# Local attention beside routed experts: exponentials turned on VectorE, sums taken with the weighted values

### Which function is being tuned?

```python
xn = layernorm(x)
# attention
q, k, v = split_heads(xn @ qkv_w.T)                 # 32 heads of 8
attn = einsum('bhnd,bhmd->bhnm', q, k) * 8 ** -0.5
attn = where(m != 0, attn * m, -inf)                # m: i-8 <= j < i+8, weight (8 - |i-j|/2) / 8
s = (softmax(attn) @ v) @ proj_w.T + proj_b
# experts: one expert for each token by the largest logit
xs = xn * sigmoid(max(xn @ router_w))
y = (silu(xs @ gate_w[e]) * (xs @ up_w[e])) @ down_w[e]
y = y + silu(xn @ shared_gate_w) * (xn @ shared_up_w) @ shared_down_w
out = x + s * silu(y)
```

### What does the change do?

The exponentials are no longer transposed by TensorE and copied by ScalarE. VectorE transposes them in blocks of 32x32, in two instructions of 16 blocks a step; the order of the strips is changed so that each such block lands in place, with a half of the keys (32 of 64) of four heads on the partitions. The weighted values are then two accumulating matmuls for each of four groups, against values of all four heads of a partition group with a column of ones beside them (132 columns), and the sums of the exponentials come out of PSUM with them. ScalarE copies the four diagonal blocks of the weighted values to SBUF, and VectorE multiplies them by the inverse sums in one instruction. The loads of the values become four a step, of 128 rows of 256 bytes each, from a padded copy in DRAM. The weighted values are formed one step earlier, and `psM` has four banks for three.

```diff
-MB = 3
+MB = 4
-LAST = U + 3
+LAST = U + 2
...
-    if n >= 5 and n % 2 == 1 and (n - 5) // 2 < T:
-        found.append(("pr", (n - 5) // 2))
+    if n >= 4 and n % 2 == 0 and (n - 4) // 2 < T:
+        found.append(("pr", (n - 4) // 2))
...
 # SyncE, spread_v(n)
-                for i in range(2):
-                    lo, hi, at = key_rows(n, i)
-                    sp.dma_start(VB[n % 2][at:at + hi - lo, i, :], v_dram[lo:hi, :]).then_inc(x_v[n % 2], 16)
+                at = first_key(n)
+                for h in range(HS):
+                    sp.dma_start(VB[n % 2][QB * h:QB * h + QB, :, :, h, 1:1 + VQ].rearrange("p i k c -> p (i k) c"),
+                                 v_dram[at:at + P, h * VQ:(h + 1) * VQ].rearrange("(a p) c -> p a c", p=QB)).then_inc(x_v[n % 2], 16)
...
 # ScalarE, in step n + 2
-            def pt_out(n):
-                act.wait_ge(a_T, n + 1)
-                if n >= 2:
-                    act.wait_ge(a_PV, n - 1)
-                copy(PTs[n % 2][:, :, :], psT[:, :, :].rearrange("p b (g c) -> p (b g) c", c=P)).then_inc(a_PT, 1)
+            def o_out(n):
+                act.wait_ge(a_rec, n + 1)
+                if n >= 1:
+                    act.wait_ge(a_nrm, n)
+                v = psV[:, :, 1:1 + 2 * HS * VW].rearrange("p j (i c) -> p j i c", c=VW)
+                o = Or[:, :, :, :, :].rearrange("p j i s d -> p j (i s) d")
+                for h in range(HS):
+                    rows = slice(QB * h, QB * h + QB)
+                    last = copy(o[rows], v[rows, :, :, HD * h:HD * h + HD])
+                last.then_inc(a_O, 1)
...
 # VectorE
-            def total(n):
+            def flipped(n):
                 dve.wait_ge(a_exp, n + 1)
-                reduce(sm[:, :], Sx[n % 3][:, :, 0:KW], AX, ALU.add).then_inc(a_sum, 1)
-                dve.wait_ge(a_sum, n + 1)
-                nc.vector.reciprocal(rs[n % 2][:, :, :, :], sm[:, :].rearrange("p (j r i) -> p j i r", j=KC, r=HS)).then_inc(a_rec, 1)
+                if n >= 2:
+                    dve.wait_ge(a_PV, n - 1)
+                for k in range(2):
+                    last = nc.vector.transpose(PTs[n % 2][:, k, :, :, :].rearrange("p j i (r q) -> p (j i r) q", q=QB),
+                                               Sx[n % 3][:, :, k * QB:(k + 1) * QB])
+                last.then_inc(a_PT, 1)
+
+            def invert(n):
+                dve.wait_ge(a_PV, n + 1)
+                for j in range(KC):
+                    sums = psV[:, j, j:j + 2 * HS * VW].rearrange("p (i c) -> p i c", c=VW)[:, :, VC * j]
+                    ins = nc.vector.reciprocal(rs[n % 2][:, j, :, :].rearrange("p i s -> p (i s)"), sums)
+                ins.then_inc(a_rec, 1)
 
             def divide(n):
-                dve.wait_ge(a_PV, n + 1)
                 dve.wait_ge(a_rec, n + 1)
+                dve.wait_ge(a_O, n + 1)
                 if n >= 1:
                     dve.wait_ge(a_OT, n)
-                ...
-                for h in range(HS):
-                    rows = slice(QB * h, QB * h + QB)
-                    last = tt(o[rows], v[rows, :, :, HD * h:HD * h + HD],
-                              inverse[rows].unsqueeze(3).broadcast_to([QB, KC, 8, HD]), ALU.mult)
-                last.then_inc(a_nrm, 1)
+                inverse = rs[n % 2][:, :, :, :].rearrange("p j i s -> p (j i s)").unsqueeze(2).broadcast_to([P, 2 * G, HD])
+                tt(O[:, :, :, :, :].rearrange("p j i s d -> p (j i s) d"), Or[:, :, :, :, :].rearrange("p j i s d -> p (j i s) d"),
+                   inverse, ALU.mult).then_inc(a_nrm, 1)
...
+            dve.wait_ge(s_zero, 2)
+            for v in VB:
+                for h in range(HS):
+                    for c in (0, 2 * VW - 1):
+                        ins = nc.vector.memset(v[QB * h:QB * h + QB, :, :, h, c:c + 1], 1.0)
+            ins.then_inc(s_one, 1)
...
-                if 0 <= n - 2 < U:
-                    total(n - 2)
+                if 0 <= n - 1 < U:
+                    flipped(n - 1)
                 for i in pair_at(n, 1)[:1]:
                     gate(i)
                     gated(i)
-                if 0 <= n - 3 < U:
-                    divide(n - 3)
-                    turned(n - 3)
+                if 0 <= n - 2 < U:
+                    invert(n - 2)
...
                 for job in jobs_of(n):
                     if job[0] in ("sg", "su"):
                         shared(*job)
+                if 0 <= n - 2 < U:
+                    divide(n - 2)
+                    turned(n - 2)
...
 # TensorE
-            def turn(n):
-                pe.wait_ge(a_exp, n + 1)
-                if n >= 1:
-                    pe.wait_ge(a_PT, n)
-                for g in range(G):
-                    last = flip(psT[:, g // 4, g % 4 * P:(g % 4 + 1) * P],
-                                Sx[n % 3][:, 2 * g:2 * g + 2, :].rearrange("p i k -> p (i k)"), ident)
-                last.then_inc(a_T, 1)
...
             def weighted(n):
                 pe.wait_ge(a_PT, n + 1)
-                pe.wait_ge(x_v[n % 2], 32 * (n // 2 + 1))
+                pe.wait_ge(x_v[n % 2], 16 * HS * (n // 2 + 1))
...
-                    pe.wait_ge(a_nrm, n)
-                for g in range(G):
-                    rows = psV[:, :].rearrange("p (j i r c) -> p j i r c", j=KC, i=2, c=VC)
-                    last = mm(rows[:, g // HS, :, g % HS, :], PTs[n % 2][:, g, :], VB[n % 2][:, :, g * VC:(g + 1) * VC], start=True, stop=True)
+                    pe.wait_ge(a_O, n)
+                for j in range(KC):
+                    for i in range(2):
+                        at = j + i * HS * VW
+                        for k in range(2):
+                            last = mm(psV[:, j, at:at + HS * VW], PTs[n % 2][:, k, j, i, :],
+                                      VB[n % 2][:, i, k, :, VW * j:VW * j + VW], start=k == 0, stop=k == 1)
                 last.then_inc(a_PV, 1)
...
-                if 0 <= n - 2 < U:
-                    turn(n - 2)
...
-                if 0 <= n - 3 < U:
-                    weighted(n - 3)
+                if 0 <= n - 2 < U:
+                    weighted(n - 2)
```

More of the change, by code:

```diff
@@ L41 @@
 VC = HS * HD
+VQ = C // HS
+VW = VC + 1
 VE = C + E
@@ L69 @@
 C_MASK = C_TILE + NT
-C_END = C_MASK + 3 * KW
+C_END = C_MASK + 6 * KW
 def constants(bias):
@@ L87, in constants @@
     key = np.arange(KW)[None, :]
-    kinds = (band, band & (key >= WIN), band & (key < QB + WIN))
+    kinds = (band & (key >= WIN), band, band, band, band, band & (key < QB + WIN))
     c[:, C_MASK:] = np.concatenate([np.where(k, 0.0, NEG) for k in kinds], 1)
@@ L94, in block_of, with mask_kind, first_key @@
     return n // 2 * 4 + n % 2 + 2 * i
[L97 to L107, removed]
+def mask_kind(n):
+    return 0 if n % UB == 0 else 2 if n % UB == UB - 1 else 1
+def first_key(n):
+    return n // UB * PADW + block_of(n, 0) % (SEQ // QB) * QB
 def pair_at(n, lag):
@@ L146, in result_at @@
 def result_at(n):
-    return [c for c in range(NC) if max(C_STEP + 2 + c, 4 * c + 7) == n]
+    return [c for c in range(NC) if max(C_STEP + 2 + c, 4 * c + 6) == n]
 ORDER = [job for n in range(-1, LAST + 1) for job in jobs_of(n)]
@@ L170, in build @@
         Sx = [sb(f"Sx{i}", [P, 2 * G, KP]) for i in range(3)]
-        PTs = [sb(f"PTs{i}", [P, G, P]) for i in range(2)]
+        PTs = [sb(f"PTs{i}", [P, 2, KC, 2, P]) for i in range(2)]
         vS = [sb(f"vS{i}", [P, BT, VE]) for i in range(2)]
-        VB = [sb(f"VB{i}", [P, 2, C]) for i in range(2)]
+        VB = [sb(f"VB{i}", [P, 2, 2, HS, 2 * VW]) for i in range(2)]
+        Or = sb("Or", [P, KC, 2, HS, HD])
         O = sb("O", [P, KC, 2, HS, HD])
@@ L176, in build @@
         mx = [sb(f"mx{i}", [P, 2 * G]) for i in range(3)]
-        sm = sb("sm", [P, 2 * G])
         rs = [sb(f"rs{i}", [P, KC, 2, HS]) for i in range(2)]
@@ L198, in build @@
         identb = sb("identb", [P, P], BF16)
-        maskb = sb("maskb", [P, 3, G, KW], BF16)
+        maskb = sb("maskb", [P, 6, HS, KW], BF16)
         slot = sb("slot", [P, T], U32)
@@ L222, in build @@
         ones = rcst[:, C_ONE - C_STAY:C_ONE - C_STAY + P]
-        maskf = rcst[:, C_MASK - C_STAY:].rearrange("p (m k) -> p m k", m=3)
+        maskf = rcst[:, C_MASK - C_STAY:].rearrange("p (m k) -> p m k", m=6)
         psS = ctx.enter_context(nc.psum_tensor("psS", [P, 2, 512], F32))
-        psT = ctx.enter_context(nc.psum_tensor("psT", [P, 2, 512], F32))
-        psV = ctx.enter_context(nc.psum_tensor("psV", [P, 512], F32))
+        psV = ctx.enter_context(nc.psum_tensor("psV", [P, KC, 512], F32))
         psM = [ctx.enter_context(nc.psum_tensor(f"psM{i}", [P, 512], F32)) for i in range(MB)]
@@ L235, in build @@
         s_x = [sem(f"s_x{i}") for i in range(len(GROUPS))]
-        s_const, s_wq, s_ws, s_wr, s_fill, s_zero, s_cast = (
-            sem("s_" + n) for n in ("const", "wq", "ws", "wr", "fill", "zero", "cast"))
+        s_const, s_wq, s_ws, s_wr, s_fill, s_zero, s_cast, s_one, s_pad = (
```

(83 more changed lines are left out.)

3 lines of the change are left out of this document (removed).

### Where does the old version spend its time?

One profiled execution on the slowest core, in us unless ns is written; L12 is line 12 of the kernel. 1 busy time (PEld: TensorE's weight loads), 2 busy tenths in 40 slices (PEclk: granted clock), 3 DMA queues, 4 the chain that ended last, 5 costly groups with the idle time before them and its releaser, 6 DMA issues.

```text
span 658.2 us, 11350 instructions
## 1 busy us (share of the span) xinstructions
PE 607.4 (92%) x3870; PEld 528.6 (80%) x3870; DVE 440.1 (67%) x901; ACT 302.2 (46%) x570; POOL 185.8 (28%) x160
## 2 busy tenths in 40 slices
PE   1689899999999999999999999999999798979994
PEld 1467789868888898889899888899889776877893
DVE  6646646895667455465445456446689999998885
ACT  1455454647563543442443443443546263635440
POOL 5001001147851010011001001101645555542230
PEclk9979999999899999999999999999999899999997
DMA  8323342112236456457456466452313333321101
GB/s 291 104 98 138 103 161 75 43 43 93 102 103 198 136 164 214 146 158 203 139 173 193 150 173 169 144 168 65 112 58 108 104 112 104 105 91 42 33 18 40
DMA packets 76424, 80.24 MB, mean 122 GB/s; under 512 B 5704, under 2 KB 73936, under 8 KB 76368
## 3 DMA queue, kind: packets, MB, share of 16 engines
q1 hardware_dynamic: 67680, 66.02, 32.3%
q0 software_dynamic: 3072, 8.39, 3.9%
q10 hardware_dynamic: 5616, 5.11, 2.3%
HBM read 56.70 MB, written 22.81 MB: 121 GB/s over the span
## 4 chain that ended last, share of the span: by engine, by line
PE 62%; DVE 17%; issue 8%; POOL 6%; ACT 5%; DMA 1%; another core or an unknown queue 0%; DVEq 0%; POOLq 0%; ACTq 0%
PE psM L969 11%; PE psV L920 11%; PE psS L890 8%; PE psM L946 5%; PE psT L899 4%; PE psM L910 4%; PE psM L978 4%; PE psM L867 3%; PE psM L927 3%; PE psM L941 3%; DVE O L745 3%; POOL EB L431 3%; ACT qBD L481 3%; ACT kBD L462 2%; DVE Sx L705 2%
## 5 line engine op out<-in xcount | busy, mean ns | idle before, releaser
L419 POOL TENSOR_TENSOR Sx<-Sx,mx 128x752 f32<-128x752 f32 x64 | 93.7, 1465 | 431.8 <-DVE mx L712 431.7
L920 PE MATMUL psV<-VB,PTs 128*128 128x64 f32 x1024 | 122.1, 273 | 7.2 <-DVE O L745 7.1
L920 PEld LDWEIGHTS psV<-VB,PTs 128*128 128x128 f32 x1024 | 119.4, 192 | 9.2 <-issue 7.3
L890 PE MATMUL psS<-kBD,qBD 128*128 128x188 f32 x512 | 104.2, 327 | 0.0
L890 PEld LDWEIGHTS psS<-kBD,qBD 128*128 128x128 f32 x512 | 87.5, 194 | 11.1 <-issue 2.9
L705 DVE TENSOR_TENSOR Sx<-psS,cst 128x752 f32<-128x752 f32 x64 | 60.1, 940 | 45.0 <-PE psS L890 42.6
L745 DVE TENSOR_TENSOR O<-psV,rs 32x128 f32<-32x128 f32 x256 | 71.5, 279 | 24.4 <-PE psV L920 19.9
L969 PE MATMUL psM<-xT,EB 128*128 128x128 f32 x624 | 77.6, 278 | 1.6 <-ACT kBD L462 1.6
L462 ACT ACTIVATE PTs<-psT 128x1024 f32<-128x1024 f32 x64 | 65.3, 1020 | 29.7 <-PE psT L899 24.7
L969 PEld LDWEIGHTS psM<-xT,EB 128*128 128x128 f32 x624 | 73.9, 192 | 4.3 <-ACT kBD L462 3.6
L492 ACT ACTIVATE Sx<-Sx 128x752 f32<-128x752 f32 x64 | 53.0, 828 | 44.0 <-POOL Sx L419 44.0
(11 more groups left out here) (108 smaller groups left out, 772.0 us busy)
## 6 DMA issues: line engine op xcount, KB each, us to landing
EB<-in_L_ffn_gate_w SPq DMA_DIRECT2D x39, 256.0 KB, 2.8
EB<-in_L_ffn_up_w SPq DMA_DIRECT2D x39, 256.0 KB, 3.1
EB<-in_L_ffn_down_w SPq DMA_DIRECT2D x39, 256.0 KB, 3.3
VB<-v_dram SPq DMA_DIRECT2D x112, 47.0 KB
stage<-xs_dram SPq DMA_DIRECT2D x39, 128.0 KB, 6.3
ys_dram<-yb ACTq DMA_DIRECT2D x39, 128.0 KB, 3.0
xs_dram<-blank SPq DMA_DIRECT2D x9, 512.0 KB, 4.9
v_dram<-vS SPq DMA_DIRECT2D x8, 512.0 KB, 3.8
```

The source lines that it names most:

```text
L419: nc.gpsimd.tensor_tensor(s, s, mx[n % 3][:, :].unsqueeze(2).broadcast_to([P, 2 * G, KW]), ALU.subtract).then_inc(a_sub, 1)
L890: last = mm(psS[:, i, j * HS * KW:(j + 1) * HS * KW], qBD[h % 2][:, j, k, :, :].rearrange("p s q -> p (s q)"), kBD[h % 2][:, j, :, k * QB: ...
L920: last = mm(rows[:, g // HS, :, g % HS, :], PTs[n % 2][:, g, :], VB[n % 2][:, :, g * VC:(g + 1) * VC], start=True, stop=True)
```

### How long did it take before?

| what | value |
|---|---|
| median of 3 runs (lowest, highest) | 661.13 us (658.65, 662.30) |
| the profiled execution: its time, its span | 660.08 us, 658.2 us |
| TensorE matmul / VectorE / ScalarE / GpSimd busy | 607.4 / 440.1 / 302.2 / 185.8 us |
| chain that ended last: TensorE / VectorE | 62% / 17% |
| mean granted TensorE clock | 0.981 |

### What was predicted before the run?

TensorE was taken to bound the kernel up to about 450 us, VectorE later. Some 30 us gained early, none in the last 28 steps, 2 us off for the drain, 1 to 2 us more at the start: 631 us, range 614 to 653.

### Did it help?

The edit saved 3.1% of the run time.

The changed kernel takes 640.81 us (median of 4 runs, 638.97 to 641.36) beside 661.55 us of the kernel before on the same chip: a ratio of 0.969, 95% interval 0.9654 to 0.9725, so 20.7 us or 3.1% faster. The profiled execution has a span of 639.3 us where it was 658.2.

What follows compares the result with a forecast made beforehand.

Steps and rivals of the forecast that it cites:

- TensorE bounds the middle, and loses 0.90 us a step: TensorE, the bound up to about 450 us: eight transposes go (1.04 us), wider matmuls add 0.14 us, net 0.90 us a step.
- This holds over the 36 steps before 420 us, some 30 us: Steps before 420 us: TensorE's net 0.90 us a step, over 36 steps less the few of the start, gives some 30 us.
- The fourth bank gives nothing that counts: Last third: what the fourth shared PSUM bank and TensorE's relief give is eaten by the wait for ScalarE; no gain counted.
- VectorE's work is even: VectorE, each step: sums, divisions and a reciprocal go (2.29 us); wide transposes, one product and two reciprocals come (2.2 us).
- The hand-over to ScalarE eats the late gain; the late steps count as zero: Last 28 steps: the product waits for ScalarE's four copies, which can cost half a microsecond a step; counted as no gain.
- The start costs 1 to 2 us, the shorter drain returns 2: Both ends: 1 to 2 us more at the start for VectorE's columns of ones, 2 us off for the shorter drain.
- The finer value loads fit: Value loads of 512 rows of 256 bytes a step should fit, as DMA is far from full.
- The way to the other side: Late steps: wide transposes at two or three times the estimate add 1.5 to 2.5 us of VectorE; slower by over 0.5%: 0.10.

### Why the prediction held in direction and range, though its account of the gain did not

The kernel became 20.7 us faster, from 661.5 to 640.8 us. Two things together made that gain: TensorE's freed work and the fourth shared PSUM bank for which the change made room; and VectorE's wait for ScalarE gave a part of it back in the late steps. With three banks instead of four the changed kernel took 661.96 us, and with the transposes put back on TensorE 669.96 us: without either of the two its whole gain is gone. Foreseen were 631 us, in a range of 614 to 653, from the freed work alone. That the time fell into the range was in part luck.

- **TensorE bounds the middle, and loses 0.90 us a step.** Right, with the fourth bank. Over steps 20 to 38 it went from 231.94 to 215.43 us busy, 0.92 us a step, in stretches of 235.70 and 215.77 us. With three banks the stretch took 226.23 us, a gain of 9.5 us for the 16.5 of freed work, as TensorE then waited 7.4 us for shared banks to be emptied. The 132-column matmuls took 134 ns where 128 were estimated. With eight transposes a step put back on TensorE the changed kernel took 669.96 us, 29.2 us more, of which 15.1 in these steps.
- **This holds over the 36 steps before 420 us, some 30 us.** This term was mis-sized. Steps 20 to 38 gave 19.9 us, but steps 0 to 20 only 4.3 (187.7 to 183.4 us). TensorE does not bound these early steps as it does the middle: it was busy for 178.4 of the 187.7 us before and for 164.7 of the 183.4 after, so most of the 13.6 us of freed work turned into idle time. In steps 0 to 12 the bank alone, in the kernel before, gave 7.1 us, and the whole change with the bank 4.6. Steps 12 to 20 gave nothing (62.44 to 62.73 us): TensorE's busy time fell by 5.6 us and its idle time grew from 1.2 to 7.2. Without the value loads 3.9 us of that came back. In the same steps VectorE waits up to 4.2 us at a time for ScalarE's copies and up to 5.2 us for a tanh of ScalarE; moving VectorE's multiplication by the inverse sums to the end of its step did not shorten these steps (62.80 us), nor did taking the copies out (62.94), and what else holds them is open.
- **The fourth bank gives nothing that counts.** Wrong; the bank was only named as relief for the last third. With three banks the changed kernel took 661.96 us, a ratio of 1.0016 (0.9993 to 1.0039) to the kernel before: no gain at all. And it pays early and in the middle, not late: steps 0 to 12 and 20 to 38 lose 8.1 and 10.5 us without it, steps 38 to 54 nothing. The fourth bank alone, in the kernel before, made it 649.43 us; room for it was made by turning all strips into one bank, which keeps the work and loses half of the exponentials:

| | three shared banks | four shared banks |
|---|---|---|
| attention as before | 661.1 us | 649.4 us |
| attention as changed | 662.0 us | 640.8 us |

  So the bank is worth 11.7 us alone and 21.2 us beside the change, and the rest of the change nothing with three banks and 8.6 us with four. The step that failed is that the whole gain was put down to the transposes: the freed work without the bank gives none. That the sum came near is luck, as the bank's gain, not counted, stood in for what the early steps did not give and the late ones lost.
- **VectorE's work is even.** Wrong in size: its busy time fell by 36.1 us over the span. The wide transpose was well estimated (0.71 us; 0.685 measured, and 1.29 for two in a row), the reciprocals were too dear (0.5 us for two; 0.24 measured). With 0.29 us for the product that makes 1.82 us a step for the 2.29 that went, 0.47 us less. It won nothing in the late steps, as the waits there grew by more. The Trainium skill, in "VectorE: DVE Perf Modes", section "The three transpose paths", has 311 ns for VectorE's 128x128 in blocks, in bf16; this trace has 311 ns for the same shape in f32.
- **The hand-over to ScalarE eats the late gain; the late steps count as zero.** The mechanism was right and the cost too low. Steps 38 to 54 took 4.5 us more (129.97 to 134.50), although VectorE was busy for 10.4 us less: it idled 28.4 us where it had idled 13.5. In one late step it waited 1.23 us for the four copies, not 0.5. In the steps of the shared expert a tanh of ScalarE stood behind the copies, and VectorE idled for 8.3 us before the instructions that need it, where it had idled for 2.0; the prediction had nothing for this. With the multiplication by the inverse sums moved to the end of VectorE's step, the same instructions in another order, the kernel took 624.17 us, and these steps 119.00 us. Of these 15.5 us 9.1 are less idle time and 6.4 less busy time; 5.7 us of the second part are less overlap with GpSimd (last section), not less waiting for ScalarE.
- **The start costs 1 to 2 us, the shorter drain returns 2.** Near. The start took 0.9 us more; from the last step's mark to the end it was 19.1 us for 21.7.
- **The finer value loads fit.** Nearly. Without them the changed kernel took 635.05 us, 5.8 us less, though the profile showed 19.0 us of TensorE's waits for them: late, those waits fall into time that TensorE has to spare.
- **The way to the other side**, wide transposes at two or three times the estimate, did not come: they cost what was estimated.

Was it good to give the copies to ScalarE? With VectorE dividing out of PSUM itself the kernel took 636.96 us, 3.9 us less than as changed: where the multiplication stands in the change, the copies don't pay. With VectorE's other work put between the reciprocals and the multiplication the same copies give 624.17 us, 12.8 us less than without them. A part of both differences is how VectorE and GpSimd happen to overlap (8.1 us more of it in steps 38 to 54 without the copies, 5.7 us less with the multiplication moved), so neither is the price of the copies alone.

### What carries over to other kernels?

When a change frees a buffer that others share, price the buffer by itself: here the freed PSUM bank decided between no gain and 20.7 us, and the freed work showed its worth only beside it. A predicted time that comes near does not show that its terms were right: look at the terms one by one. A round trip to another engine inside one step costs the tight engine the other's whole duration, and delays what stands behind it on the other engine; put the engine's own independent work between the two halves. And a gain of so much a step counts only in the steps where that engine is bound: read busy and idle time by steps, not by one window of the middle.

### What did the runs show of the hardware?

The same f32 instruction on two SBUF tensors on VectorE (128x512) took 2.01 us where GpSimd's addition (1.27 us, from 505.13 on) lay over it and 0.68 us where it did not. GpSimd's addition beside the slow one, in the kernel after:

```profile
505.13 1.27 POOL L445 TENSOR_TENSOR xnT<-EB,xnT 128x512 f32<-128x512 f32 x1
```

GpSimd's instructions beside the fast one (482.54 to 483.22 us), in the kernel with the multiplication by the inverse sums moved to the end of VectorE's step:

```profile
482.21 1.24 POOL L437 DMA_INDIRECT EB<-ys_dram,slot  x1
483.76 1.07 POOL L437 DMA_INDIRECT EB<-ys_dram,slot  x1 [0.30 <-issue]
```

0.68 and 1.27 make 1.95, so the slow one was about as long as the two one after the other. The gathering load that GpSimd issued over the fast one did not do this. The whole delay fell on VectorE, although its instruction is recorded as starting 0.17 us before GpSimd's: the addition took 1.27 us here and 1.28 to 1.29 us in the kernel with that multiplication moved, where it lay over VectorE's work on the scores and the maxima (L718, L725). The Trainium skill says in "SBUF — State Buffer", section "Who interferes with whom", that a VectorE instruction with two SBUF inputs contends with a GpSimd instruction that reads SBUF, and that the shared ports are an exclusive lock; the trace agrees, with 2.01 us for 0.68.

How much of this a kernel has depends on what its order lays side by side. VectorE's instructions of the final product (L796, L803 and L806 of the kernel after) took in steps 38 to 54:

| kernel | us |
|---|---|
| before | 40.9 |
| after | 35.7 |
| after, with the multiplication moved | 30.0 |
| after, without ScalarE's copies | 43.8 |

So half of the 10.4 us by which VectorE's busy time fell there with the change, and 5.7 of the 6.4 us with the multiplication moved, are less overlap and not less work. As the change made these steps longer and not shorter, this is no source of the 20.7 us. The change also made a new case of it: the one wide multiplication by the inverse sums reads two SBUF tensors, where the four narrow ones had read PSUM, and takes 519 ns in the mean of these steps and 0.28 to 0.29 us where nothing lies over it.
